# A reordered zone head, and scores and maxima one step earlier in three softmax attentions

### Which function is being tuned?

```python
scores = q @ k.T / sqrt(8)        # 16 heads of 8, over 64 tokens
p = softmax(scores)               # exp(s - max(s)), divided by its sum
x = x + (p @ v) @ W_out + b
...
xn = layernorm(x)                                    # the zone mixture
w = softmax(tanh(mean(xn, tokens) @ W1 + b1) @ W2 + b2)   # a router for each sequence
keep the 3 largest of 8 weights and scale them to a sum of 1
z = sum over kept zones of w * gelu(xn @ Wa[zone]) @ Wb[zone]
x = x + (xn + z)
```

### What does the change do?

In the attentions, TensorE issues `scores(i+2)` directly in front of `turn_p(i)`, where before it came directly behind it (at the start of iteration i+1), and VectorE does `front(i+1)` at the end of pair i, so in front of `back(i-1)`. In the zone stage, ScalarE copies each transposed group a second time, into the accumulator, which takes the place of a memset and of GpSimd's sum of x and xn; two banks take the transposes in turn; the other memset stands after the first three sequences; the selection by zone is two wide comparisons and sixteen matmuls in place of 25 small operations and two matmuls; a small Gelu stands ahead of the loop.

```diff
@@ -397,10 +397,9 @@
             values("v1", 0)
             if rope:
                 scores(0)
+            scores(1)
             for i in range(n):
                 g, j = i // NT, i % NT
-                if i + 1 < n:
-                    scores(i + 1)
                 if j == 0:
                     keys(g + 1) if rope else turn(g + 1)
                 if j == 1:
@@ -425,6 +424,8 @@
                         values("v0", g + 1)
                 if j == 2:
                     values("v1", g + 1) if rope else turn_out(g - 1)
+                if i + 2 < n:
+                    scores(i + 2)
                 turn_p(i)
                 if i == NT * NEXT + 3 and kind is SELF:
                     turn_next()
@@ -656,10 +657,11 @@
                 g, j = i // NT, i % NT
                 if i >= 2:
                     back(i - 2)
-                front(i)
-                if i == 0 and not rope:
-                    take_values("v0", 0)
-                    take_values("v1", 0)
+                if i == 0:
+                    front(0)
+                    if not rope:
+                        take_values("v0", 0)
+                        take_values("v1", 0)
                 if j == 0:
                     rotate("k", g + 1, 0)
                     rotate("kr", g + 1, 1)
@@ -684,6 +686,8 @@
                     ahead.stats(v, s, g - 2, g - 2)
                 if j == 3:
                     residual(g - 1)
+                if i + 1 < n:
+                    front(i + 1)
             back(n - 2)
             back(n - 1)
             residual(NG - 1)
@@ -963,13 +967,14 @@
     T, U = ZT, ZT * ZU
     TOK = ZU * S
     ahead = AheadNorm(e)
-    names = PN_SEMS + AH_SEMS + ("pool_done r1_mm r1_act r2_mm lg_done ex_done cnt_mm cnt_cp q_done u_mm seq_done w_done rows_done zeroed "
-                       "dve_own x_sum x_in0 x_in1 x_in2 x_in3 w_in0 w_in1 w_in2 w_in3 up_mm act_done down_mm "
+    names = PN_SEMS + AH_SEMS + ("pool_done r1_mm r1_act r2_mm lg_done ex_done cnt_mm cnt_cp u_mm seq_done w_done rows_done zeroed "
+                       "dve_own acc_in sel_done x_in0 x_in1 x_in2 x_in3 w_in0 w_in1 w_in2 w_in3 up_mm act_done down_mm "
                        "acc_done z_mm x_cp st_done add_done act_own l_done d_exp d_done w_exp factors_own "
                        "pool_sum dve_sum x_done first_xn first_tr")
     with block_of(nc, "zone_ffn", names) as (block, s):
         room = Room(e.arena)
-        xn, hid = room.pair(GT), room.pair(FC * TOK)
+        xn, hid_all = room.pair(GT), room.take(2 * FC * TOK)
+        hid, sel = (lambda t: hid_all[:, (t % 2) * FC * TOK:(t % 2 + 1) * FC * TOK]), hid_all[0:NS, 0:E * U]
         xnT_all, acc, wt_all, xT_all = room.take(NG * GT), room.take(NG * GT), room.take(4 * 2 * FC * P), room.take(4 * TOK)
         acc2, staged = room.take(NG * GT), room.pair(2 * S)
         xnT = lambda g: xnT_all[:, g * GT:(g + 1) * GT]
@@ -977,18 +982,18 @@
         wt = lambda t: wt_all[:, (t % 4) * 2 * FC * P:(t % 4 + 1) * 2 * FC * P]
         xT = lambda t: xT_all[:, (t % 4) * TOK:(t % 4 + 1) * TOK]
         fourth = lambda name, t: s[f"{name}{t % 4}"]
-        ln = PipedNorm(e, s, room, e.X, xn, 1e-5, dstT=xnT, bank=e.bank(7))
+        turned = lambda g: e.bank(7 - 2 * (g % 2))
         pooled, hr = room.take(NS), room.take(NS)[0:32, :]
         small = room.take(15 * E)[0:NS, :]
         lg, keep, count, pad, ends, offs, pos, here = (small[:, i * E:(i + 1) * E] for i in range(8))
         mx, tot, steps = small[:, 64:65], small[:, 65:66], room.take(E * 16)
         ends_all, pad_all, offs_all, cnt_all, ex = (room.take(n) for n in (E, E, E, E, T))
-        tmp, one8 = room.take(1024), room.take(E)
-        q, qw, mine = room.take(U)[0:NS, :], room.take(U)[0:NS, :], room.take(T * E)
+        tmp, one8, spare = room.take(1024), room.take(E), room.take(4)
+        mine = room.take(T * E)
         wtab, seqs, rows = room.take(U), room.take(U).bitcast(I32), room.take(T).bitcast(I32)
         r1, r2 = e.bank(6)[0:32, 0:NS], e.bank(6)[0:NS, 64:64 + E]
         before, total = e.bank(5)[0:NS, 0:E], e.bank(5)[:, E:2 * E]
-        seq_ps, w_ps = e.bank(4)[:, 0:U], e.bank(4)[:, U:2 * U]
+        seq_ps, w_ps = e.bank(4)[:, 0:U], e.bank(3)[:, 0:U]
 
         @block.sync
         def _(sp):
@@ -1048,7 +1053,12 @@
                     ins.then_inc(s["down_mm"], 1)
 
             for g in range(NG):
-                ln.turn(pe, g)
+                if g >= 2:
+                    pe.wait_ge(s["acc_in"], g - 1)
+                for j in range(NT):
+                    pe.wait_ge(s["ln_xn"], NT * g + j + 1)
+                    ins = pe.transpose(turned(g)[:, j * P:(j + 1) * P], xn(g)[:, j * P:(j + 1) * P], e.ident)
+                ins.then_inc(s["ln_tr"], 1)
             pe.wait_ge(s["pool_done"], NG)
             pe.matmul(r1, W("W1"), pooled, start=True, stop=True).then_inc(s["r1_mm"], 1)
             pe.wait_ge(s["r1_act"], 1)
@@ -1057,9 +1067,15 @@
             pe.wait_ge(s["cnt_cp"], 1)
             pe.matmul(before, W("below")[0:NS, 0:NS], keep, start=True, stop=True)
             pe.matmul(total, e.ones[0:NS, :], keep, start=True, stop=True).then_inc(s["cnt_mm"], 1)
-            pe.wait_ge(s["q_done"], 1)
-            pe.matmul(seq_ps, W("first"), q, start=True, stop=True)
-            pe.matmul(w_ps, e.ones[0:NS, :], qw, start=True, stop=True).then_inc(s["u_mm"], 1)
+            for z in range(E):
+                if z % 4 == 0:
+                    pe.wait_ge(s["sel_done"], z // 4 + 1)
+                ins = pe.matmul(seq_ps, W("first"), sel[:, z * U:(z + 1) * U], start=(z == 0), stop=(z == E - 1))
+            ins.then_inc(s["u_mm"], 1)
+            for z in range(E):
+                ins = pe.matmul(w_ps, lg[:, z:z + 1].broadcast_to([NS, P]), sel[:, z * U:(z + 1) * U],
+                                start=(z == 0), stop=(z == E - 1))
+            ins.then_inc(s["u_mm"], 1)
             pe.wait_ge(s["w_done"], 1)
             up(0)
             for t in range(T):
@@ -1104,7 +1120,9 @@
 
             a.activation(e.dec, L3("decay"), ACT.Exp).then_inc(s["d_exp"], 1)
             for g in range(NG):
-                ln.copy(a, g)
+                a.wait_ge(s["ln_tr"], g + 1)
+                a.activation(xnT(g), turned(g), ACT.Copy).then_inc(s["ln_xT"], 1)
+                a.activation(group(acc, g), turned(g), ACT.Copy).then_inc(s["acc_in"], 1)
             a.wait_ge(s["r1_mm"], 1)
             a.activation(hr, r1, ACT.Tanh, bias=W("b1"), scale=1.0 / S).then_inc(s["r1_act"], 1)
             a.wait_ge(s["lg_done"], 1)
@@ -1126,6 +1144,7 @@
                 ins.then_inc(s["st_done"], 1)
 
             factors()
+            a.activation(spare, e.mhalf[:, 0:4], ACT.Gelu_apprx_tanh)
             a.wait_ge(s["seq_done"], 1)
             for t in range(3):
                 sequence(t)
@@ -1165,15 +1184,11 @@
 
             for i in range(2):
                 ahead.rstd(p_, s, NG - 2 + i, i, 1e-5)
-            for g in range(NG):
-                p_.wait_ge(s["ln_xn"], NT * (g + 1))
-                p_.tensor_tensor(e.X(g), e.X(g), xn(g), ALU.add).then_inc(s["x_sum"], 1)
-            p_.memset(acc2, 0.0)
-            p_.memset(acc, 0.0).then_inc(s["zeroed"], 1)
-            p_.wait_ge(s["zeroed"], 1)
             p_.wait_ge(s["seq_done"], 1)
             for t in range(3):
                 sequence(t)
+            p_.memset(acc2, 0.0).then_inc(s["zeroed"], 1)
+            p_.wait_ge(s["zeroed"], 1)
             for t in range(T):
                 sequence(t + 3)
                 summed(t)
@@ -1190,7 +1205,6 @@
 
             def scale(g):
                 if g >= 2:
-                    v.wait_ge(s["x_sum"], g - 1)
                     v.wait_ge(s["ln_tr"], g - 1)
                 if g == NG - 2:
                     v.wait_ge(s["ah_rstd"], 2)
@@ -1229,20 +1243,12 @@
                 own.step(v.tensor_tensor(pos, before, offs_all[0:NS, :], ALU.add))
                 own.step(v.tensor_scalar(pos, pos, 1.0, None, ALU.add))
                 own.step(v.tensor_tensor(pos, pos, keep, ALU.mult))
-                for z in range(E):
-                    places_z, w_z = pos[:, z:z + 1], lg[:, z:z + 1]
-                    part = tmp[0:NS, (z % 2) * 512:(z % 2) * 512 + U]
-                    if z == 0:
-                        own.step(v.tensor_scalar(q, W("slots")[0:NS, :], places_z, None, ALU.is_equal))
-                        own.step(v.tensor_scalar(qw, W("slots")[0:NS, :], places_z, w_z, ALU.is_equal, ALU.mult))
-                    else:
-                        v.scalar_tensor_tensor(out=q, in0=W("slots")[0:NS, :], scalar=places_z, in1=q,
-                                               op0=ALU.is_equal, op1=ALU.add)
-                        own.step(v.tensor_scalar(part, W("slots")[0:NS, :], places_z, w_z, ALU.is_equal, ALU.mult))
-                        own.step(v.tensor_tensor(qw, qw, part, ALU.add))
-                v.tensor_scalar(pos, pos, 0.0, None, ALU.mult).then_inc(s["q_done"], 1)
```

(7 more changed lines are left out.)

### What does the profiler show before the change?

How to read it: one execution, slowest core, us unless ns; L and a number is a source line. 1 busy time by engine, 2 the same in 40 slices (tenths; PEclk the granted TensorE clock), 3 DMA queues, 4 the chain that set the end, 5 groups by cost and what they waited for, 6 DMA issues and landing times. The chain is left out here.

```text
span 3033.0 us, 72999 instructions
## 1 busy us (share of the span) xinstructions
PE 2596.8 (86%) x28133; PEld 1848.2 (61%) x28133; DVE 1933.1 (64%) x4360; ACT 1307.6 (43%) x2212; POOL 1441.3 (48%) x1589
## 2 busy tenths in 40 slices
PE   7989849999999989786788888696787998999995
PEld 5655539977777766664233333254456887887884
DVE  5767752157777678432799999745665676766423
ACT  3543434421111144222665665353443665666543
POOL 5756622241313066253788888653662123222655
PEclk9999969999999999798899999997898999999998
DMA  9300015620000010043222222100000000001575
GB/s 332 101 1 2 2 39 171 174 72 3 2 3 3 2 45 2 29 128 112 70 70 70 67 67 70 35 1 4 2 2 9 6 16 13 13 9 35 168 214 151
DMA packets 116631, 175.64 MB, mean 58 GB/s; under 512 B 33984, under 2 KB 79296, under 8 KB 115648
## 3 DMA queue, kind: packets, MB, share of 16 engines
q1 hardware_dynamic: 101344, 154.43, 16.9%
q0 software_dynamic: 7168, 14.78, 1.4%
q10 hardware_dynamic: 7776, 1.77, 0.3%
HBM read 148.45 MB, written 38.40 MB: 62 GB/s over the span
## 5 line engine op out<-in xcount | busy, mean ns | idle before, releaser
L3307 POOL TENSOR_TENSOR arena<-arena 128x512 f32<-128x512 f32 x256 | 321.1, 1272 | 63.7 <-DVE arena L3399 56.5
L3399 DVE TENSOR_TENSOR_SCAN arena<-ps,arena 128x512 f32<-128x512 f32 x256 | 312.8, 1222 | 32.3 <-ACT ps L3242 29.7
L744 POOL TENSOR_SCALAR arena<-arena 128x4 f32<-128x4 f32 x93 | 21.3, 229 | 583.7 <-DVE arena L736 544.7
L3089 PE MATMUL ps<-arena,const_w 128*128 128x512 f32 x512 | 274.5, 621 | 16.7 <-DVE arena L3407 15.6
L163 PEld LDWEIGHTS ps<-L_attn_w,arena 128*128 128x128 f32 x1920 | 236.3, 196 | 51.6 <-issue 34.5
L163 PE MATMUL ps<-L_attn_w,arena 128*128 128x128 f32 x1920 | 254.9, 284 | 8.9 <-ACT arena L3172 4.7
L3242 ACT ACTIVATE ps<-arena,aneg 128x504 f32<-128x504 f32 x256 | 166.5, 677 | 61.6 <-DVE arena L3399 60.9
L2121 ACT ACTIVATE arena<-ps,L_attn_w 128x512 f32<-128x512 f32 x64 | 44.0, 687 | 330.2 <-PE ps L2048 330.2
L3407 DVE TENSOR_TENSOR arena<-arena,ps 128x512 f32<-128x512 f32 x256 | 170.6, 667 | 0.0
L3089 PEld LDWEIGHTS ps<-arena,const_w 128*128 128x128 f32 x512 | 94.0, 196 | 107.6 <-DVE arena L3407 68.7
L2048 PE MATMUL ps<-arena,L_attn_w 128*128 128x512 f32 x336 | 159.2, 610 | 0.0
(11 more groups left out here) (598 smaller groups left out, 6433.4 us busy)
## 6 DMA issues: line engine op xcount, KB each, us to landing
arena<-b_rows SPq DMA_DIRECT2D x128, 256.0 KB, 3.2
arena<-zone_w SPq DMA_DIRECT2D x54, 512.0 KB, 3.6
pair_in<-pair_free SPq DMA_DIRECT2D x1, 17680.0 KB, 78.5
ct_all<-pair_w SPq DMA_DIRECT2D x30, 578.0 KB
arena<-rt SPq DMA_DIRECT2D x24, 384.0 KB, 3.3
arena<-pair_w SPq DMA_DIRECT2D x10, 578.0 KB
arena<-pair_in SPq DMA_DIRECT2D x40, 130.0 KB, 3.4
arena<-ctx SPq DMA_DIRECT2D x16, 256.0 KB, 4.1
```

The source lines that it names most:

```text
L3089: pe.matmul(acc(c), e.ident, hc(m, c), start=(k == 0), stop=(k == N - 1)).then_inc(s["acc_mm"], 1)
L3307: q.tensor_tensor(bu(m, c), du(g, c), bs(m), ALU.mult).then_inc(s["bu_done"], 1)
L3399: v.tensor_tensor_scan(hs(m, c), at(2 * m + c), bu(m, c), 0.0, ALU.mult, ALU.add).then_inc(s["hs_done"], 1)
```

### How fast was the old version?

| what | value |
|---|---|
| median of 3 runs | 3035.78 us |
| the profiled execution's time, and its span | 3034.8 us, 3033.0 us |
| TensorE matmul / weight load busy | 86% / 61% |
| VectorE, ScalarE, GpSimd busy | 64%, 43%, 48% |
| maximum, L619, 128x1024 | x96, 1215 ns each |
| subtraction, L621, 128x1024 | x96, 1225 ns each |
| exponential, L465, 128x1024 | x96, 1055 ns each |
| copy of the turned weights, L471, 128x1024 | x96, 1024 ns each |
| granted TensorE clock, mean | 0.938 |

### What did the forecast say?

The prediction took TensorE as nearly full in the softmax attentions, 22 to 24 of each 25 us. 3035.8 + 24 for the attentions - 6.5 for the zone head gives 3053; it predicted 3052 us, range 3028 to 3066.

### Did it help?

Change in run time: +1.5%.

The changed kernel takes 3080.14 us (median of 4 runs, 3077.6 to 3082.97), the kernel before 3035.34 us: a ratio of 1.0147, 95% interval 1.0136 to 1.0159, so 45 us slower. The prediction had 3052 us and at most 3066 us.

The account below looks back on a forecast made before the run.

Parts of the forecast that it names:

- the waits that it named: In the attentions, heads would wait for ScalarE's bared 1.02 us copy and for a division behind 2.4 us of VectorE work.
- the sum for the three attentions: Over eight groups: self attention +9, rotary +6, plain +9, together +24 us.
- The first step that failed: Weights' copy before the heads: 0.1 us bare behind a full projection, 0.7 behind short transposes, 1.1 at stage's end.
- The forecast's terms for the maximum: VectorE's earlier maximum delays pair two's heads 1.7 us, about 0.4 us net; in the rotary attention about 1 us a group.
- the 9 of the forecast: Plain attention: the new order would cost +9 us over eight groups.
- the forecast of 6 us in that stage: Rotary attention: +6 us over eight groups, as heads come into the ring of VectorE and the shared bank.
- The second step that failed: In the three attentions, the +24 us held no term for a lower granted clock on TensorE.
- little to win: In the softmax attentions TensorE already works 22 to 24 us of each 25 us, so the new order can win little.
- The way to a faster kernel that it named: Attentions: earlier maximum takes VectorE out of the loop, TensorE idles less; with the zone head 3018 us; chance of faster 0.23.
- The 3.06 us of the small operation under GpSimd's memset: Zone head: the 3.06 us of a 64x8 operation under GpSimd's memset would go.
- about 5 us for this and the selection together: Zone head: selection, 9.2 us on VectorE, becomes two 1.1 us operations and eight 0.9 us matmuls on the path: about 5 us.
- 1 to 2 us more from a better clock: Zone head: a busier TensorE, whose granted clock is 0.5 there, would give 1 to 2 us.

### Why the kernel became slower, and why by more than forecast

The prediction said slower, by 17 us; it was 45 us. The direction is right, and the waits that it named all came. The range ended 14 us short because the sum for the three attentions was too small: +24 us forecast, 55.8 us in the profiled executions. Two steps of it failed. The waits that the scores' new place lays bare were under-sized, and the clock that TensorE is granted was left out of the attentions.

**The main cause is the scores' new place on TensorE.** Before, a pair's scores stood between the turn of the weights and the heads, and hid ScalarE's 1.02 us copy. Now they stand ahead of the turn, and TensorE waits for the copy. With the zone stage's change and this move alone the kernel took 3057.0 us against 3026.0 us without the move: 31 us. In the full change the heads wait 12.2, 5.7 and 18.7 us for the copy in the self, rotary and plain attention, where each waited 1.1 us before. With the copy cut in two halves of 0.60 us, the heads starting after the first, TensorE's wait at the heads fell from 12.3 to 4.5 us in the self attention. Over the three attentions the halves took away 13.2 of the 24.1 us of idle time that this move adds.

**The first step that failed: the price of that move.** The forecast's terms for the maximum come to about 14 us (0.4 us a group in the self and the plain attention, 1 us a group in the rotary one, eight groups each), which leaves about 10 of its 24 us for the scores' move. That move measured 31.0 us alone. In the self attention the forecast had 0.1 us bare behind a full projection and 0.7 behind the short transposes; the waits are 0.22 and 0.25, and 0.68 us. In the plain one they are 0.22, 0.68 and 1.11 us in a group, near the forecast's 0.1, 0.7 and 1.1; but eight groups of that, with 8 x 0.4 for the division and less the 6.7 us of waits for the exponential, are 15.2 + 3.2 - 6.7 = 11.7 us and not the 9 of the forecast, and the idle time grew by 14.3 us. In the rotary attention the forecast sized the copy of the weights alone, but two more copies of ScalarE, the transposed inputs and outputs, were hidden behind the scores too. Bare, they hold the query projection for 8.6 us and the output projection for 8.1 us, in waits of up to 1.3 us. So the forecast of 6 us in that stage met 15.3 us.

**The maximum's new place on VectorE cost nearly what was forecast.** The prediction had the heads wait for a division that now stands behind 2.4 us of maximum and subtraction: a 1.7 us later start for the second pair of each group, 0.4 us net of a wait that goes, and 1 us a group in the rotary attention. The wait came as said, 1.65 us. With the zone stage's change and this move alone the kernel took 3038.5 us, 12.5 us more than without the move, and TensorE's idle time grew by 4.1 us in the self attention (0.5 a group), 6.1 in the rotary (0.8 a group) and 1.3 in the plain one.

**The second step that failed: the clock, put at nothing in the attentions.** In the full change the same matmuls of the three attentions took 16.3 us longer than before. In the self attention the granted clock is 0.95 over 195 us, so 0.05 x 195 = 10 us of full-speed work were not done, against 0.01 x 172.5 = 2 us before. The trace shows such a place: after a wait of 1.65 us the scores took 1.88 us instead of 1.09, and the granted clock read 0.50 for a stretch of 2 us, with 1.00 before the wait and 1.00 again 6 us after it. The Trainium skill, on the page TensorE: Matmul & The Clock Gate, in Part 1: The HAM clock gate, says that the engine runs at 1.2 or 2.4 GHz by how busy it was recently; these readings of 0.50 and 1.00 agree with that.

Ten idle transposes in front of those heads, which changed no dependence, test it in the kernel with only the maximum moved. The clock of its self attention, 0.91 or 0.92 in four of nine stretches of 20 us, rose to 1.00 in all but the first, and the kernel's median fell by 10.2 us, or by 7.9 us when one takes off that the kernel before was 2.3 us faster beside it. Some of this is clock that was lost before the maximum was moved: the plain attention's rose from 0.96 to 1.00, and it was 0.97 with the old order. By the medians the two moves cost 31.0 and 12.5 us alone and 54.1 us together. The mean granted clock is 0.936 with both and 0.940 with either alone, which by the estimate of 0.0035 x 3080 = 11 us covers the missing 10.6 us. That the clock causes them is read from this and not shown, as no run held the clock with both moves.

**What was right: little to win.** The waits for the exponential (9.4 us in the rotary attention, 6.7 us in the plain one) are gone after the change, as the prediction had it, but they are less than what took their place. The way to a faster kernel that it named, VectorE out of the loop, did not come.

**The zone stage gave 11.5 us instead of 6.5.** The 3.06 us of the small operation under GpSimd's memset became 0.16 us, as forecast. The forecast had about 5 us for this and the selection together (only so do its terms make 6.5), and this measured 2.9 + 1.9 us: the selection's sixteen matmuls, of which eight were forecast on the path, all stand in front of the first tile. It had 1 to 2 us more from a better clock, and that did not come, as the clock is 0.50 to 0.53 in this part before and after. Two terms were missed. One is the norm in front, which was taken as unchanged: VectorE's twelve scalings fell from 5.18 to 3.14 us, and each later group of four from 1.68 to 1.10 us. With 5 groups more that is 2.04 + 5 x 0.58 = 4.9 us. The other is the small Gelu ahead of the loop, which takes a table load of 1.28 us off the first tile. These make 11.0 of the 11.5 us.

GpSimd's eight sums ran beside the scalings before (the first began 1.75 us into the twelve), and are gone; that these caused it is read from the two traces, and no run shows it by itself. The Trainium skill, on the page SBUF — State Buffer, under Who interferes with whom, says that a VectorE operation in a two-port mode and a GpSimd operation block each other in full, and names tensor_scalar as one that can enter such a mode. The small operation's 3.06 us, which end with the 3.51 us memset that began before it, agree with it; the 5.18 against 3.14 us would fit it.

**Still open** is the rest of what the scores' place costs. The rotary stage's bare copies, seen as 16.7 us of waits, were not shortened by themselves, and the clock was not held in the full change.

### What carries over to other kernels?

An instruction that stands between a producer and its consumer on a full in-order engine hides a wait even where the trace shows none. Before moving it, list every result of another engine that is consumed behind it, and ask what covers each then. Count waits and the clock apart, as idle time and as busy time of the same matmuls: here the three attentions lost 39.6 us as waits and 16.3 us by the clock. If a wait can't go, cheap matmuls inside it can be worth more than they cost. A memset on GpSimd may be paid for by VectorE, here with 3 us. And a saving that ends at one consumer is not yet one on the path: the selection was 3.9 us shorter for the sequences' places, but 1.9 us for the first tile.

### What did the runs show that was not expected?

Ten idle transposes per group made the kernel with the maximum moved 8 to 10 us faster: the plain attention took 165.67 us at a clock of 1.00, no more than with the old order (165.93 us at 0.97). With one copy of 1024 columns cut in two of 512, and the scores and the maximum in their places of before, the kernel was the fastest of all, 3015.64 us against 3033.2 us. That is 8 to 10 us less than with whole copies, though TensorE's idle time in the three attentions fell by only 1.4 us; its granted clock was higher in each execution, and why is not shown.
